# Cross-attention and a quantised feed-forward layer: contexts in pairs of batches, last 64 channels on two halves of TensorE's rows

## The chip, the core and the metric

The kernel runs on one core of a Trainium2 chip. The time is the device time of one execution in microseconds (us). Before the change three runs took 351.82, 351.85 and 353.21 us, median 351.85. The engines are named as the profile names them: PE is TensorE's matmul, PEld its weight load, DVE is VectorE, ACT is ScalarE, POOL is GpSimd, SP is SyncE, which only issues transfers here. A letter q (SPq) marks an engine's queue.

## What is computed

There are 32 batches of 128 tokens with 256 channels (x), and for each batch a context of 128 tokens with 192 channels.  Cut to what matters:

```python
x = x + cross_attention(layernorm(x), ctx)      # 16 heads of 16 channels, f32
#   q = ln(x) @ Wq + bq ; k = ctx @ Wk + bk ; v = ctx @ Wv + bv
#   softmax(clip(q k^T / 4)) v, then @ Wo + bo
x = x + ffn(layernorm(x))                       # 256 -> 704 -> 256
#   inputs, weights and the hidden layer are rounded to 8-bit steps;
#   h = silu(gate) * up ; the scale of x and of h is one maximum over all batches
```

Since the scale of the feed-forward layer's input is a maximum over all 32 batches, the attention of every batch has to end before the feed-forward layer starts.

## The kernel before

The attention is a software pipeline with one step per batch, written out in `step(b)` of each engine. Every engine runs its own instructions in the order in which the code issues them, and waits on counting semaphores (`act_km`, `pe_v`, ...). There is no scheduler: the order around the change is the order of the calls in each `step`.

In step b TensorE (`step`, from L574) turns the row maxima of batch b (`turn_shifts`, L512), projects batch b-3's attention (`project_out`, L483), turns the normalised rows of batch b+2 (`turn_rows`, L472), computes the shifted scores of b (L530, 16 matmuls of 32 rows) and the plain scores of b+1 (L501, 8 matmuls of 32 rows), weighs the values of b-1 (L550, 16 matmuls onto 32 columns each), and then does the projections: keys of b+2 (`project_keys`, L434 and L436), queries of b+2 (L450) and values of b+1 (`project_values`, L461 and L462). All of these are f32, and each f32 matmul shows as two MATMUL instructions in the trace. The 192 context channels are split into 128 and 64; a row of ones below the 64 carries the bias of keys and values, so that the second part has 65 rows.

PSUM has four banks of scores (`ps_s`) and four more, A to D, that change tenants: the four tiles of shifted scores, then weighted values (A), keys (B), queries (C) and values (D). `tenant` waits until the one before has been read.

ScalarE (`step`) copies the turned rows (L787), takes the negative part of the four tiles (`negative`, four Relus, L746), does the first half's Exp (L752), evacuates keys (L781, two copies that mask even and odd heads), queries (L763) and values (L772), and does the second half's Exp (L752). VectorE (`step`) takes the row maximum of the scores (L1037, 2.3 us), clamps it into `shifts` (L1049, 128x16), transposes the weighted values of b-2 (L1125), forms `qa` (L1062) from queries and turned shifts, adds the residual (L1182), clips the second half's Exp of b-1 (L1072), transposes back (L1134) and takes statistics; extra work on the feed-forward weights is hung onto chosen steps (MAXIMA, ROUNDED; on ScalarE SCALED). GpSimd clips the first half's Exp (L938), does small parts of both layer norms, divides the attention, adds the output bias to x (L996) and forms `ka` from the keys (L930).

The steps run from b = -6 to 30; those below 0 fill the pipeline. `last_batches` does batch 31. Filler matmuls (`keep_busy`, L402) stand before the pipeline, at step 0 and around the last batch.

Of the kernel before, what the change touches and what calls it, by code (L numbers as in the profile page):

```python
# [22 lines left out]
P = 128  # L23
# [74 lines left out]
def xattn_ffn(nc, x, ctxT, Wq, Wk, Wv, Wo, vectors, w_gate, w_up, w_down, consts, out):  # L98
    with ExitStack() as stack:
# [6 lines left out]
        def sem(name):  # L106
# [7 lines left out]
        evenodd = sb("evenodd", [P, 2])  # L114
        own_rows = sb("own_rows", [P, 2])
# [41 lines left out]
            "consts_in vectors_in wk_in wq_in wv_in wo_in ctx0_in ctx1_in x0_in x1_in wg_in wu_in wd_in out0_done out1_done "  # L157
            "pe_s pe_m pe_st pe_pv pe_k pe_xt pe_v pe_q pe_wo "
            "dve_init dve_max dve_m dve_qa dve_clip dve_o dve_rc dve_at dve_divided dve_x1 dve_st1 dve_st2 dve_mv1 dve_mv2 "
# [11 lines left out]
        with ExitStack() as phase_a:  # L171
            def sba(name, shape, dt=F32):
                return phase_a.enter_context(nc.sbuf_tensor(name, shape, dt))

            ctx = [sba(f"ctx{k}", [P, 2, S]) for k in range(2)]
            wq = sba("wq", [P, KC, C])
# [16 lines left out]
            km = [sba(f"km{k}", [P, KC, 2, S]) for k in range(2)]  # L193
# [5 lines left out]
            vaug = [sba(f"vaug{k}", [P, H, 32]) for k in range(2)]  # L199
# [17 lines left out]
        with ExitStack() as phase_b:  # L217
# [60 lines left out]
        early = (LATE - 1) % 2  # L278
        late_o = ka[early][:, :, :, :].rearrange("p c e t -> p (c e t)").rearrange("p (h r) -> p h r", h=H)
        late_attn = km[early][:, 0, :, :].rearrange("p e t -> p (e t)").rearrange("p (h d) -> p h d", h=H)  # L280
        late_attnT = km[early][:, 1, :, :]
# [4 lines left out]
        MAXIMA = {0: [(0, m) for m in range(6)], 1: [(1, 0), (1, 1)], 2: [(1, 2)], 3: [(1, 3)], 4: [(1, 4)], 5: [(1, 5)]}  # L286
# [39 lines left out]
        NINIT = 9  # L326
        NCONST = 6

        @block.sync
        def _(eng):  # L330
# [14 lines left out]
            def load_ctx(b):  # L345

                wait(eng, s["pe_v"], (b - 2).count())
                src = b.rows(ctxT)
                eng.dma_start(ctx[b.par][:, 0:1, :], src[:, 0:P, :].rearrange("o c t -> c o t")) \
                   .then_inc(s[f"ctx{b.par}_in"], 16)  # L350
                eng.dma_start(ctx[b.par][0:CK2, 1:2, :], src[:, P:CK, :].rearrange("o c t -> c o t")) \
                   .then_inc(s[f"ctx{b.par}_in"], 16)

            def step(b):
# [4 lines left out]
                if (b + 2).there():  # L359
                    load_ctx(b + 2)  # L360

                if b.i is None and b.c == 0:
                    gate_or_up_load(eng, w_up, wu_f, "wu_in")
# [34 lines left out]
        def _(eng):  # L398
# [26 lines left out]
            def project_keys(b):  # L425
                n = b + 2
                if not n.there():
                    return
# [1081 lines left out]
```

## Time and profile before

| what | value |
|---|---|
| median of three runs | 351.85 us |
| the profiled execution | 352.74 us, its span 350.8 us |
| PE busy | 324.6 us, 93% of the span |
| DVE busy | 317.5 us, 91% |
| ACT busy | 277.3 us, 79% |
| POOL busy | 246.8 us, 70% |
| first turned shifts (batch 0) | 14.48 us after the span's start |
| last turned shifts (batch 31) | 243.91 us |
| chain that ended last | PE 52%, DVE 24%, ACT 10%, issue 9% |

The span is the time between the first and the last instruction of the profiled execution; 1.9 us lie around it. Busy times overlap between engines, so that they don't add up to the span. Between the first and the last turned shifts lie 31 steps in 229.4 us, 7.4 us each; the rest of the span is the start and the feed-forward layer. "The chain that ended last" follows the program back from its last instruction, at each step to what released it.

### The profile page before, as it was taken

What the parts mean: (1) busy time and instruction counts of PE and PEld (TensorE: products, weight loads), DVE (VectorE), ACT (ScalarE), POOL (GpSimd) and SP (SyncE); (2) the same over time, 40 slices, a digit from 0 to 9 for tenths busy, and PEclk for the clock granted to TensorE, in tenths of its full rate; (3) what the DMA queues carried; (4) which work ended last, traced back from release to release, by engine and by line L of the source; (5) the groups of instructions that cost most, each with busy time, mean ns of one, the idle gap of its engine ahead of it and who ended that gap; (6) DMA issues with size and microseconds to landing.
All of it is one profiled execution on the core that took longest, in us unless ns stands there. A gap on an engine that the chain in (4) does not pass through costs nothing.

```text
span 350.8 us, 10842 instructions
## 1 busy us (share of the span) xinstructions
PE 324.6 (93%) x3992; PEld 243.0 (69%) x3999; DVE 317.5 (91%) x633; ACT 277.3 (79%) x525; POOL 246.8 (70%) x419
## 2 busy tenths in 40 slices
PE   7889999999999899999999999999869999987995
PEld 4668787877888678888888888886724443444552
DVE  3789999999999999999899999999977899999997
ACT  3388877898887898888888879886919999929980
POOL 4856688998889799889989899866424575721341
PEclk9999999999999999999999999999989999999999
DMA  6634011110011110011100100000000000000445
GB/s 180 180 111 140 29 34 47 31 29 28 28 36 47 27 31 29 29 34 49 29 28 29 36 17 15 14 13 2 2 0 3 0 3 0 2 0 1 152 149 179
DMA packets 19759, 15.70 MB, mean 45 GB/s; under 512 B 2426, under 2 KB 19452, under 8 KB 19708
## 3 DMA queue, kind: packets, MB, share of 16 engines
q1 hardware_dynamic: 18704, 14.16, 13.3%
q10 hardware_dynamic: 1004, 0.86, 0.9%
q8 instruction: 32, 0.52, 0.6%
q14 instruction: 19, 0.16, 0.1%
HBM read 10.82 MB, written 4.19 MB: 43 GB/s over the span
## 4 chain that ended last, share of the span: by engine, by line
PE 52%; DVE 24%; ACT 10%; issue 9%; DMA 2%; POOL 1%; DVEq 0%; POOLq 0%; ACTq 0%
PE ps_g L530 6%; PE ps_s L501 6%; PE ps_g L550 6%; PE ps_g L450 6%; DVE mx L1037 5%; PE ps_s L483 4%; PE ps_g L434 4%; PE ps_g L436 3%; PE ps_g L461 3%; ACT Hb L875 3%; PE ps_g L462 3%; PE ps_g L402 3%; DMA out<-y 2%; PE ps_g L662 2%; DVE qa L1062 2%
## 5 line engine op out<-in xcount | busy, mean ns | idle before, releaser
L746 ACT ACTIVATE pT<-ps_g 128x512 f32<-128x512 f32 x126 | 65.1, 604 | 22.8 <-PE ps_g L530 22.7
L1037 DVE TENSOR_REDUCE mx<-ps_s 128x16 f32<-128x2048 f32 x32 | 73.3, 2290 | 3.8 <-PE ps_s L501 3.2
L752 ACT ACTIVATE pT<-pT 128x1024 f32<-128x1024 f32 x63 | 67.4, 1070 | 0.0
L1021 POOL TENSOR_TENSOR Hb<-Hb,upc 128x512 f32<-128x512 f32 x23 | 29.0, 1276 | 24.1 <-ACT upc L881 15.3
L938 POOL TENSOR_SCALAR pT<-pT 128x1024 f32<-128x1024 f32 x31 | 32.3, 1041 | 17.6 <-ACT pT L752 16.2
L530 PE MATMUL ps_g<-qa,ka 32*128 32x128 f32 x1024 | 37.5, 282 | 3.1 <-issue 2.3
L530 PEld LDWEIGHTS ps_g<-qa,ka 32*128 32x128 f32 x1024 | 32.2, 186 | 9.0 <-issue 8.9
L501 PE MATMUL ps_s<-km,qT 32*128 32x256 f32 x512 | 34.6, 379 | 3.3 <-ACT xhT L787 2.5
L450 PE MATMUL ps_g<-xhT,wq 128*128 128x128 f32 x256 | 33.9, 275 | 0.6 <-ACT xhT L787 0.6
L550 PE MATMUL ps_g<-pT,vaug 128*32 128x128 f32 x992 | 33.5, 276 | 0.0
L930 POOL TENSOR_TENSOR ka<-km,spare_row 128x512 f32<-128x512 f32 x32 | 33.5, 1046 | 0.0
L483 PE MATMUL ps_s<-wo,attnT 128*128 128x256 f32 x124 | 32.0, 381 | 0.8 <-DVE attnT L1134 0.8
L550 PEld LDWEIGHTS ps_g<-pT,vaug 128*32 128x32 f32 x992 | 25.2, 109 | 10.1 <-ACT pT L746 9.9
L450 PEld LDWEIGHTS ps_g<-xhT,wq 128*128 128x128 f32 x256 | 31.1, 191 | 0.8 <-issue 0.8
L968 POOL TENSOR_TENSOR attn<-o,rc 128x256 f32<-128x256 f32 x31 | 19.6, 631 | 16.4 <-DVE rc L1127 16.4
L781 ACT ACTIVATE km<-ps_g,evenodd 128x256 f32<-128x256 f32 x64 | 26.9, 472 | 3.6 <-PE ps_g L436 3.6
L1062 DVE SCALAR_TENSOR_TENSOR qa<-qT,own_rows,ps_s 128x256 f32<-128x256 f32 x64 | 26.0, 448 | 3.9 <-PE ps_s L512 3.7
L434 PE MATMUL ps_g<-ctx,wk 128*128 128x128 f32 x128 | 28.0, 301 | 0.3 <-ACT pT L746 0.3
L978 POOL TENSOR_TENSOR rstd<-vareps,minus_half 128x1 f32<-128x1 f32 x30 | 28.0, 934 | 0.0
L875 ACT ACTIVATE Hb<-ps_g,gate_scale 128x512 f32<-128x512 f32 x40 | 27.6, 726 | 0.3 <-PE ps_g L662 0.2
L501 PEld LDWEIGHTS ps_s<-km,qT 32*128 32x128 f32 x512 | 24.6, 186 | 4.4 <-issue 3.3
L1026 POOL TENSOR_TENSOR y<-y,X 128x512 f32<-128x512 f32 x7 | 8.9, 1270 | 25.9 <-DVE y L1433 25.9
(179 smaller groups left out, 820.2 us busy)
## 6 DMA issues: line engine op xcount, KB each, us to landing
X<-in_x SPq DMA_DIRECT2D x32, 128.0 KB, 2.3
out<-y SPq DMA_DIRECT2D x15, 256.0 KB, 2.4
ctx<-in_ctxT SPq DMA_DIRECT2D x32, 64.0 KB, 1.8
ctx<-in_ctxT SPq DMA_DIRECT2D x32, 32.0 KB, 2.0
wd_f<-in_w_down SPq DMA_DIRECT2D x1, 704.0 KB, 4.4
wg_f<-in_w_gate SPq DMA_DIRECT2D x1, 640.0 KB, 4.4
wu_f<-in_w_up SPq DMA_DIRECT2D x1, 640.0 KB, 4.5
wq<-in_Wq ACTq DMA_DIRECT2D x1, 256.0 KB, 4.2
```

Source lines behind the costliest of these rows:

```text
L434: eng.matmul(BANK_B[:, c * P:(c + 1) * P], wk[:, 0, c * P:(c + 1) * P], ctx[n.par][:, 0, :], start=True, stop=False)
L450: mm = eng.matmul(BANK_C[:, c * P:(c + 1) * P], wq[:, k, c * P:(c + 1) * P], xhT[:, k, :], start=(k == 0), stop=(k == KC - 1))
L483: mm = eng.matmul(bank[:, 0:C], attnT[:, k, :], wo[:, k, :], start=(k == 0), stop=(k == KC - 1))
L501: mm = eng.matmul(ps_s[:, w, 2 * c * P:2 * (c + 1) * P], qT[b.par][rows, c, :], km[b.par][rows, c, :, :].rearrange("p e t -> p (e t)"), st ...
L530: mm = eng.matmul(bank[:, j * P:(j + 1) * P], ka[b.par][rows, c, e, :], qa[rows, c, e, :], start=True, stop=True)
L550: mm = eng.matmul(strips[32 * j:32 * j + 32, w // 2, w % 2], vaug[m.par][:, head(w, j), :], pT[m.par][:, w, j * P:(j + 1) * P].rearrange(" ...
L746: eng.activation(pT[b.par][:, w, :], STRIPS[w], ACT.Relu, scale=-1.0).then_inc(s["act_neg"], 1)
L752: eng.activation(tiles, tiles, ACT.Exp, scale=-1.0).then_inc(s["act_exp"], 1)
L875: eng.activation(hidden(g, m), ps_gate[i % 2][:, :], ACT.Silu, scale=gate_scale[:, m:m + 1]) \
L930: eng.tensor_tensor(ka[n.par][:, :, :, :], km[n.par][:, :, :, :], row, ALU.add).then_inc(s["pool_ka"], 1)
L1037: eng.tensor_reduce(mx[:, :, :], ps_s[:, :, :].rearrange("p w (j t) -> p w j t", j=4), AX.X, ALU.max).then_inc(s["dve_max"], 1)
L1062: rows = eng.scalar_tensor_tensor(out=qa[:, :, e, :], in0=qT[b.par][:, :, :], scalar=own_rows[:, e:e + 1], in1=shift, op0=ALU.mult, op1=AL ...
```

## The change

The context is loaded and projected by pairs of batches. A pair's keys are made in two chunks of 128 output channels, each for both batches at once (256 columns); one chunk is made per step, three steps ahead. Scores of either batch need both chunks. Values are still made per batch, one step earlier than before. The last 64 context channels are loaded twice, onto rows 0 to 63 for the values and rows 64 to 127 for the keys, and the two matmuls on them stand next to each other. The row of ones is gone: the key bias is added by ScalarE while it copies (`bias=`), and the value bias goes through Wo into the output bias (`spread_bias`), which GpSimd adds to x later (`with_bias`), in two for one in steps 9 to 12. Queries now stand ahead of keys on TensorE and on ScalarE. The first pair's keys and the first two values are done in steps -2 and -1. There are twice as many buffers of keys (`kms`) and values (`vaug`). The maxima of the second weight are taken one step later, `wo` is loaded one step earlier and `w_up` one later, and four of the eight filler matmuls ahead of the last batch are gone.

TensorE, end of a step, from weighing the values to the next turned shifts; before:

```order
L550 MATMUL ps_g<-pT,vaug 32x4x32 x16
L434 MATMUL ps_g<-ctx,wk 128x128
L436 MATMUL ps_g<-ctx,wk 128x128
L434 MATMUL ps_g<-ctx,wk 128x128
L436 MATMUL ps_g<-ctx,wk 128x128
L450 MATMUL ps_g<-xhT,wq 128x128 x4
L461 MATMUL ps_g<-wv,ctx 128x256
L462 MATMUL ps_g<-wv,ctx 128x256
L512 MATMUL ps_s<-consts_sb,shifts 128x128 x2
```

Here keys are four matmuls of 128 columns, then queries, then values. After:

```order
L601 MATMUL ps_g<-pT,vaug 32x4x32 x16
L510 MATMUL ps_g<-xhT,wq 128x128 x4
L456 MATMUL ps_g<-ctx,wk 128x256
L466 MATMUL ps_g<-wv,ctx 128x256
L461 MATMUL ps_g<-ctx_tail,wk 128x256
L469 MATMUL ps_g<-wv,ctx_tail 128x256
L563 MATMUL ps_s<-consts_sb,shifts 128x128 x2
```

The queries have moved ahead, keys are two matmuls of 256 columns, and their second part (L461) stands between the two parts of the values (L466 and L469).

TensorE at the start, from its first work on batch 0 to that batch's scores; before:

```order
L472 MATMUL ps_s<-consts_sb,xh 128x128 x2
L434 MATMUL ps_g<-ctx,wk 128x128
L436 MATMUL ps_g<-ctx,wk 128x128
L434 MATMUL ps_g<-ctx,wk 128x128
L436 MATMUL ps_g<-ctx,wk 128x128
L450 MATMUL ps_g<-xhT,wq 128x128 x4
L501 MATMUL ps_s<-km,qT 128x256 x8
```

The turned rows (L472) come first and one batch's keys lie between them and the queries. After:

```order
L456 MATMUL ps_g<-ctx,wk 128x256
L461 MATMUL ps_g<-ctx_tail,wk 128x256
L456 MATMUL ps_g<-ctx,wk 128x256
L461 MATMUL ps_g<-ctx_tail,wk 128x256
L521 MATMUL ps_s<-consts_sb,xh 128x128 x2
L510 MATMUL ps_g<-xhT,wq 128x128 x4
L552 MATMUL ps_s<-kms,qT 128x256 x8
```

Both key chunks of the first pair now stand ahead of the turned rows (L521), and nothing stands between these and the queries (L510).

ScalarE in one step, from the Relus to the next copy of turned rows; before:

```order
L746 ACTIVATE pT<-ps_g 128x512 x4
L752 ACTIVATE pT<-pT 128x1024
L781 ACTIVATE km<-ps_g,evenodd 128x2x128 x2
L763 ACTIVATE qT<-ps_g,vectors_sb 128x128 x2
L772 COPY vaug<-ps_g 128x16x16
L752 ACTIVATE pT<-pT 128x1024
L787 COPY xhT<-ps_s 128x256
```

The keys (L781) are copied before queries and values. After:

```order
L811 ACTIVATE pT<-ps_g 128x512 x4
L817 ACTIVATE pT<-pT 128x1024
L828 ACTIVATE qT<-ps_g,vectors_sb 128x128 x2
L849 ACTIVATE kms<-ps_g,evenodd_bk,evenodd 128x2x128 x2
L837 COPY vaug<-ps_g 128x16x16
L817 ACTIVATE pT<-pT 128x1024
L856 COPY xhT<-ps_s 128x256
```

The queries (L828) come first, and the keys (L849) stand directly ahead of the values (L837) and the second Exp.

The diff, cut to its core:

```diff
-            "B": [("T1", 0, "act_neg", 4, 2), ("K", 2, "act_km", 2, 2)],
+            "B": [("T1", 0, "act_neg", 4, 2), ("K", 3, "act_km", 2, 2)],
...
-            "D": [("T3", 0, "act_neg", 4, 4), ("V", 1, "act_v", 1, 1)],
+            "D": [("T3", 0, "act_neg", 4, 4), ("V", 2, "act_v", 1, 1)],
...
-        MAXIMA = {0: [(0, m) for m in range(6)], 1: [(1, 0), (1, 1)], 2: [(1, 2)], 3: [(1, 3)], 4: [(1, 4)], 5: [(1, 5)]}
+        MAXIMA = {0: [(0, m) for m in range(6)], 2: [(1, 0), (1, 1)], 3: [(1, 2)], 4: [(1, 3)], 5: [(1, 4)], 6: [(1, 5)]}
...
+        def keys_read(b):
+            return 4 * (b.c // 2) + 4
...
+            def load_ctx(n):
+                k = n // 2
+                wait(eng, s["pe_v"], n - 2)
+                done = s[f"ctx{k % 2}_in"]
+                eng.dma_start(ctx[k % 2][:, :, :], ctxT[n:n + 2, 0:P, :].rearrange("b c t -> c b t")).then_inc(done, 16)
+                for half in (0, CK2):
+                    eng.dma_start(ctx_tail[k % 2][half:half + CK2, :, :],
+                                  ctxT[n:n + 2, P:CK, :].rearrange("b c t -> c b t")).then_inc(done, 16)
...
                 if b.i is None and b.c == 0:
+                    load_bv()
+                    load_wo()
+                if b.i is None and b.c == 1:
                     gate_or_up_load(eng, w_up, wu_f, "wu_in")
...
-            def project_keys(b):
...
-                for c in range(KC):
-                    eng.matmul(BANK_B[:, c * P:(c + 1) * P], wk[:, 0, c * P:(c + 1) * P],
-                               ctx[n.par][:, 0, :], start=True, stop=False)
-                    mm = eng.matmul(BANK_B[:, c * P:(c + 1) * P], wk[0:CK2 + 1, 1, c * P:(c + 1) * P],
-                                    ctx[n.par][0:CK2 + 1, 1, :], start=False, stop=True)
-                mm.then_inc(s["pe_k"], 1)
+            def begin_keys(n, bank):
+                k, c = n.c // 2, n.c % 2
+                eng.wait_ge(s[f"ctx{k % 2}_in"], 48 * (k // 2) + 48)
+                eng.matmul(bank[:, 0:2 * S], wk[:, 0, c * P:(c + 1) * P], ctx[k % 2][:, :, :].rearrange("p b t -> p (b t)"),
+                           start=True, stop=False)
+            def end_keys(n, bank):
+                k, c = n.c // 2, n.c % 2
+                eng.matmul(bank[:, 0:2 * S], wk[CK2:P, 1, c * P:(c + 1) * P],
+                           ctx_tail[k % 2][CK2:P, :, :].rearrange("p b t -> p (b t)"),
+                           start=False, stop=True).then_inc(s["pe_k"], 1)
+            def begin_values(n, to):
+                eng.matmul(to, ctx[n.c // 2 % 2][:, n.par, :], wv[:, 0, :], start=True, stop=False)
+            def end_values(n, to):
+                eng.matmul(to, ctx_tail[n.c // 2 % 2][0:CK2, n.par, :], wv[0:CK2, 1, :],
+                           start=False, stop=True).then_inc(s["pe_v"], 1)
...
+            def project_keys_and_values(b):
+                keys, values = b + 3, b + 2
...
+            def spread_bias():
+                eng.wait_ge(s["wo_in"], 128)
+                eng.wait_ge(s["dve_bv"], 1)
+                for k in range(KC):
+                    mm = eng.matmul(BANK_SPARE[:, 0:C], bv_wide[:, k, :], wo[:, k, :], start=(k == 0), stop=(k == KC - 1))
+                mm.then_inc(s["pe_bias"], 1)
...
                 turn_rows(b)
+                if b.c == 2:
+                    spread_bias()
                 shifted_scores(b)
                 scores(b + 1)
                 weigh(b)
-                project_keys(b)
                 project_queries(b)
-                project_values(b)
+                project_keys_and_values(b)
...
-                keep_busy(BANK_B, wg_q[:, 1, 0:P], wg_q[:, 0:2, 0:C], 8)
+                eng.wait_ge(s["act_neg"], prev.count(4, 4))
+                keep_busy(BANK_B, wg_q[:, 1, 0:P], wg_q[:, 0:2, 0:C], 4)
...
+                    eng.activation(kms[k % 2][:, :, c, e, :], bank[:, 0:2 * S].rearrange("p (b t) -> p b t", b=2),
+                                   ACT.Identity, scale=evenodd[:, e:e + 1], bias=evenodd_bk[:, c, e:e + 1]) \
                        .then_inc(s["act_km"], 1)
...
+            def with_bias(b):
+                if b < 2 or b > 29:
+                    return []
+                return [b - 2] if b < 9 else [2 * b - 11, 2 * b - 10] if b < 13 else [b + 2]
...
+                if b.c == 2:
+                    eng.wait_ge(s["pe_bias"], 1)
+                    eng.wait_ge(s["vectors_in"], 16)
+                    eng.tensor_tensor(bo_all[:, :, :], BANK_SPARE[:, 0:C].rearrange("p (o c) -> p o c", o=1),
+                                      bo_sb[:, :, :], ALU.add).then_inc(s["dve_bo"], 1)
```

## Rows read from the trace of the kernel before

**Rows 1.** The chain that ended last, one quiet step (start us, us, what).
```profile
153.74 0.42 PE ps_g L434 x2
154.16 0.22 PE ps_g L436 x2
...
154.83 0.89 PE ps_g L450 x8
155.72 0.43 PE ps_g L461 x2
156.16 0.43 PE ps_g L462 x2
...
159.03 0.87 PE ps_s L501 x16
...
160.91 0.42 PE ps_g L434 x2
```

**Rows 2.** Timeline, same step (start us, us, engine, line, out<-in [idle before]).
```profile
150.66 1.01 PEld L530 LDWEIGHTS ps_g<-qa,ka 32*128 32x128 f32 x32 [0.17 <-issue]
...
151.92 2.06 ACT L746 ACTIVATE pT<-ps_g 128x512 f32<-128x512 f32 x4 [0.79 <-PE ps_g L530]
...
153.84 1.08 ACT L752 ACTIVATE pT<-pT 128x1024 f32<-128x1024 f32 x1
...
155.02 1.04 POOL L938 TENSOR_SCALAR pT<-pT 128x1024 f32<-128x1024 f32 x1
...
155.59 0.50 DVE L1049 TENSOR_SCALAR shifts<-mx 128x16 f32<-128x16 f32 x1
...
156.09 0.68 DVE L1125 STREAM_TRANSPOSE o<-ps_g 128x512 f32<-128x512 f32 x1
...
156.97 0.79 DVE L1062 SCALAR_TENSOR_TENSOR qa<-qT,own_rows,ps_s 128x256 f32<-128x256 f32 x2
...
157.83 1.01 PEld L530 LDWEIGHTS ps_g<-qa,ka 32*128 32x128 f32 x32 [0.17 <-issue]
```

**Rows 3.** Timeline of VectorE in step 14, a step with weight work before it.
```profile
119.18 0.19 DVE L1049 TENSOR_SCALAR shifts<-mx 128x16 f32<-128x16 f32 x1
```

**Rows 4.** Timeline of TensorE in the down projection, 128 and 64 rows.
```profile
327.54 0.27 PE L723 MATMUL ps_g<-wdT,hq 128*128 128x256 bf16 x1
327.74 0.28 PE L724 MATMUL ps_g<-wdT,hq 64*128 64x256 bf16 x1
327.95 0.39 PE L723 MATMUL ps_g<-wdT,hq 128*128 128x256 bf16 x2
```

**Rows 5.** Timeline, same step as Rows 2: ScalarE's evacuations and VectorE's clip.
```profile
154.87 0.84 ACT L781 ACTIVATE km<-ps_g,evenodd 128x256 f32<-128x256 f32 x2
...
156.63 0.37 ACT L772 COPY vaug<-ps_g 128x256 f32<-128x256 f32 x1 [0.24 <-PE ps_g L462]
...
156.90 1.06 ACT L752 ACTIVATE pT<-pT 128x1024 f32<-128x1024 f32 x1
...
158.22 0.68 DVE L1072 TENSOR_SCALAR pT<-pT 128x1024 f32<-128x1024 f32 x1
```

**Rows 6.** The chain that ended last, from the start to step 1.
```profile
8.78 1.15 PE ps_s L501 x16
...
11.27 0.38 ACT xhT L787
...
13.78 0.86 PE ps_g L402 x2
14.64 0.23 PE ps_s L512 x2
...
21.98 0.79 issue
```

**Rows 7.** Timeline ahead of the last batch.
```profile
242.28 0.98 DVE L1049 TENSOR_SCALAR shifts<-mx 128x16 f32<-128x16 f32 x1
...
243.91 0.38 PE L512 MATMUL ps_s<-consts_sb,shifts 128*128 128x128 f32 x2
```

More of the change, by code:

```diff
@@ L175, in xattn_ffn @@
             ctx = [sba(f"ctx{k}", [P, 2, S]) for k in range(2)]
+            ctx_tail = [sba(f"ctx_tail{k}", [P, 2, S]) for k in range(2)]
             wq = sba("wq", [P, KC, C])
@@ L407, in _ @@
             eng.wait_ge(s["consts_in"], 16)
-            eng.wait_ge(s["dve_init"], 2)
             def tenant(b, name, bank):
@@ new lines, in first_keys @@
+            def first_keys():
+                eng.wait_ge(s["wk_in"], 32)
+                for n, bank in ((Ix(0), BANK_B), (Ix(1), BANK_D)):
+                    begin_keys(n, bank)
+                    end_keys(n, bank)
+            def project_keys_and_values(b):
+                keys, values = b + 3, b + 2
+                if keys.there():
+                    tenant(b, "K", "B")
+                    begin_keys(keys, BANK_B)
+                if values.there():
+                    tenant(b, "V", "D")
+                    begin_values(values, BANK_D[:, 0:C])
+                if keys.there():
+                    end_keys(keys, BANK_B)
+                if values.there():
+                    end_values(values, BANK_D[:, 0:C])
@@ L452, in project_queries @@
                 mm.then_inc(s["pe_q"], 1)
-            def project_values(b):
-                n = b + 1
-                if not n.there():
-                    return
-                tenant(b, "V", "D")
-                if n.i is None and n.c == 0:
-                    eng.wait_ge(s["wv_in"], 32)
-                eng.matmul(BANK_D[:, 0:C], ctx[n.par][:, 0, :], wv[:, 0, :], start=True, stop=False)
-                eng.matmul(BANK_D[:, 0:C], ctx[n.par][0:CK2 + 1, 1, :], wv[0:CK2 + 1, 1, :],
-                           start=False, stop=True).then_inc(s["pe_v"], 1)
             def turn_rows(b, bank=BANK_XT):
@@ L489, in scores @@
                     return
-                wait(eng, s["act_km"], b.count(2, 2))
+                eng.wait_ge(s["act_km"], keys_read(b))
                 wait(eng, s["act_q"], b.count())
@@ L790, in step @@
                 n = b + 2
+                if b.c == -2:
+                    keys(Ix(0))
+                    rows(n)
+                    keys(Ix(1), BANK_D)
+                    queries(n)
+                    return
+                if b.c == -1:
+                    rows(n, BANK_A[:, :])
+                    queries(n)
+                    keys(b + 3)
+                    eng.wait_ge(s["pe_v"], 2)
+                    values(b + 1)
+                    values(b + 2, BANK_D[:, C:])
+                    return
                 if n.there():
-                    if n.i is None and n.c == 1:
-                        rows(n, BANK_A[:, :])
-                    else:
-                        rows(n)
+                    rows(n)
                 for w in range(4):
@@ L799, in step @@
                 if n.there():
-                    keys(n)
                     queries(n)
-                if (b + 1).there():
-                    values(b + 1)
+                if (b + 3).there() and b.c >= 0:
+                    keys(b + 3)
+                if n.there():
+                    values(n)
                 exps(b, 1)
@@ L1029, in _ @@
         def _(eng):
-            for k in range(2):
-                eng.memset(ctx[k][CK2:CK2 + 1, 1, :], 1.0).then_inc(s["dve_init"], 1)
             def row_max(b):
```

138 lines of the change are left out of this document (82 added, 56 removed).

## The prediction

> **What bounds the kernel now.** I read the chain of waits first, because TensorE is busy 93% of the span and the change takes work off TensorE. In a quiet step (no weight work) the chain lies on TensorE without a break: the key projection starts at 153.74 and the next one at 160.91, so a step is 7.17 us, and its own keys, queries and values take 0.42 + 3 × 0.22 + 0.89 + 0.43 + 0.43 = 2.83 of that [rows 1]. The reader could stop here and call the step TensorE-bound.
>
> The timeline of the same step shows a second round of the same length [rows 2]. All times below count from the weight load of the shifted scores at 150.66. ScalarE starts its four Relus at 1.26, the first Exp at 3.18; GpSimd clips that Exp's result from 4.36 to 5.40; VectorE's tiny `shifts` operation, 128x16, starts at 4.93 and ends at 5.43, with the clip. It takes 0.50 here and 0.19 in a step where no clip runs beside it [rows 2, 3]. Then come the transpose at 5.43, `qa` from 6.31 to 7.10, and the next weight load of the shifted scores at 7.17. Every link follows the one before within 0.1 us except where `shifts` waits out the clip. So two rounds of 7.17 us lie side by side: TensorE's sum of work, and shifted scores → Relus → Exp → GpSimd clip → `shifts` → `qa` → shifted scores. Only the first contains the projections that the change touches. No key, query or value operation stands ahead of the first Exp in ScalarE's step, before or after the change.
>
> **The change part by part.**
>
> TensorE in a quiet step. Removed: the 2.83 above. In it the first matmul pair of the keys costs 0.42 instead of 0.22: it follows matmuls on a quarter of the columns, and the 0.20 is the price of entering another tile shape with 128 columns of f32 weights [rows 1]. Added: queries, now first and paying that 0.20, 1.09; the first 128 channels of the key chunk and of the values, each 256 columns like a value matmul, 2 × 0.43; the two last-64-channel matmuls, 0.43 if they overlap on the two row halves and 0.86 if not; and two more entries, into half rows and back out. Overlap I take as given: 16 score matmul instructions of 256 columns on four row groups take 0.87 where one full-row pair takes 0.43, four abreast [rows 1]. The entry has two neighbours. Going between 128 and 64 rows in the down projection, starts are 0.20 and 0.21 apart where neighbours of one shape are 0.11 apart, so 0.10 each way with bf16 weights [rows 4]; the f32 row says 0.20. I take 0.20, the row with the same weight type and width, and keep 0 (hidden wherever TensorE waits anyway) to 0.20. Sum: 1.09 + 0.86 + 0.43 + 2 × 0.20 = 2.78, 0.05 less than before; at 0.10 it is 0.25 less, at 0 it is 0.45 less, without overlap 0.38 more.
>
> The Trainium skill's page "TensorEngine Tiling (Array Packing)", Overview, promises up to 2× for a contraction of at most 64; by that rule alone the step would lose 0.43. The same page, Tiling Modes, Key Properties, says that changing the tiling mode drains the engine. The trace agrees with the second by the gaps of 0.10 and 0.20 above, and with both the sum is the 0.05.
>
> ScalarE in a quiet step. The key copy no longer runs while TensorE does queries and values; it waits for the last-64 matmul. TensorE reaches that end at 3.08 + 1.09 + 0.86 + 0.20 + 0.43 = 5.66, so the copy starts at about 5.70. Before, the value copy started at 5.97 and the second Exp at 6.24, 0.27 later [rows 5]. Now 0.80 of key copy (0.84, ends overlapping) comes first: the second Exp starts at 5.70 + 0.80 + 0.27 = 6.77, 0.53 later, and ends at 7.83. Who waits for it is VectorE's clip, which stood at 7.56 with 0.26 to spare after that Exp's end at 7.30 [rows 5]; it goes to about 7.90. Queued behind it on VectorE are the transpose back, two statistics, the row maximum and `shifts`. From this clip to the next `shifts` is 158.22 to 155.59 + 7.17, 4.54 [rows 2, 5]; then 0.19 if unhindered [rows 3], and 1.74 from the end of `shifts` to the shifted scores [rows 2]. Two steps therefore take at least 7.90 + 4.54 + 0.19 + 1.74 = 14.37, or 7.18 each. If VectorE, now later, meets a GpSimd operation as `shifts` meets the clip, up to 0.5 is added over two steps, 0.25 each. I take 0.10 per step, for the 26 or so steps between the start and the end: +2.6, bounds 0 and +6.5. The round through GpSimd stays at 7.17, so TensorE's 0.05 (or 0.25) gives nothing back.
>
> The start. Before, scores of batch 0 begin at 8.78, after one batch's keys (1.08 as in a quiet step) and with the copy of the turned rows hidden beside them; the first `shifts` transposes are at 14.64 [rows 6]. Now both chunks of the pair come ahead: four matmuls of 0.43 and three further entries between shapes plus one back, 4 × 0.20, 2.52 in place of 1.08, +1.45; and nothing covers the copy of the turned rows, 0.38 with 0.2 on its sides [rows 6], +0.6. Then, ahead of the same transposes, TensorE does a key chunk and two batches' values: three leading parts 1.29, one overlapped tail 0.43, one alone 0.43, four entries 0.80, 2.95 in place of 1.94, +1.0. VectorE has its `shifts` long ready by then, and the filler matmuls of 0.86 stay [rows 6]. Sum +3.05, say 3.1, bounds +2.2 (entries at half price, and what lies there besides) and +4 (the bias of the keys, fetched in pieces of four bytes, comes late and holds ScalarE's first copy).
>
> Step 2. Spreading the bias adds two matmul pairs of 0.43 on TensorE; the chain has 0.79 in which TensorE stood before the shifted scores of step 1, and step 2 is like it [rows 6], so 0.1 is left. VectorE waits for them and adds one operation of half the size of `qa`'s pair, 0.4, then may wait for `w_up`, which is issued a step later behind sixteen small transfers. I take +0.8, bounds 0 and +2. Adding the bias to x for two batches in steps 9 to 12 I cost at nothing: GpSimd's clip then starts about 0.7 later, at 5.1, and lets `shifts` at 4.93 go first; if `shifts` is later, the clip holds it up by up to 0.7, four times.
>
> The end. The last turned `shifts` are ready at 243.26, but TensorE takes them at 243.91, behind eight filler matmuls and the last values [rows 7]. Four fillers and the values are gone: −0.6, which the link to `shifts` allows.
>
> Sum: 3.1 + 2.6 + 0.8 − 0.6 = +5.9 on the profiled execution's 352.74 (span 350.8, 1.9 around it). The runs' median is 351.85, 0.9 lower, so I forecast 357.8.
>
> **The rivals.**
>
> TensorE is the bound and the round through GpSimd gives way (faster). For it: the chain lies on TensorE without a break [rows 1]. Against: the links above. It decides where entries cost 0.10 or less and VectorE's `shifts` slips ahead of the clip: steps of 6.90 rather than 7.17, 26 × 0.27 = 7.0 less, and the 2.6 falls away: 357.8 − 9.6 = 348.2.
>
> Nothing gained, little lost. The start costs 2.2, step 2 hides, quiet steps take 7.12 since the clip on VectorE is not late after all: 2.2 − 0.6 − 1.3, 352.1.
>
> The halves do not overlap, because the two passes of one f32 matmul follow each other on one half. Then a step takes 0.38 more, less what TensorE stood idle, say 0.3: 26 × 0.3 + 3.1 + 0.8 = 11.7, 363.6. The score rows speak against it; two groups may differ from four.
>
> **How the numbers follow.** Forecast 0.56 (its own range 354 to 361), faster rival 0.20, even 0.14, no overlap 0.10. A measurement here can tell 0.5%, 1.8 us, from no change. Faster: 0.20 plus 0.01 of the even case, 0.21. Same: the rest of the even case and 0.04 of the forecast's low end, 0.17. Slower: 0.62. The range runs from 349.0 to 362.8: it leaves out the better part of the faster rival and a little over half of the no-overlap case.
>
> **What would show it.** The last-64 pairs: starts of keys and values within 0.05 of each other, or 0.43 apart; and the gap before them and after, 0.1 or 0.2. A quiet step: 7.17 to 7.3, with `shifts` still ending with GpSimd's clip or VectorE's clip waiting for ScalarE's second Exp; a step under 7.1 breaks the forecast, and shows which of the two rounds was the real one. The start: scores of batch 0 near 10.9 and first turned `shifts` near 17.7 instead of 8.78 and 14.64. The end: last turned `shifts` within 0.1 of their being ready.

## The result, and where the time went

The changed kernel takes 376.12 us (median of 4 runs, 374.82 to 377.51) beside 352.53 for the kernel before (4 runs): a ratio of 1.066, 95% interval 1.063 to 1.069. Where the executions of one kernel fall into two groups, as those of experiment 1 do (355.2 to 356.4 and 363.0 to 363.1), its ratio is that of the faster group. The forecast was 357.8 and the range ended at 362.8. The direction was right; the loss, 23.6, is four times the 5.9 forecast.

The span of the profiled execution is 373.1, 22.3 more than before. Three marks on TensorE's timeline split it, the first turned `shifts` (14.48 before, 24.20 now), the last (243.91 and 266.92) and the end: the start lost 9.7, the 31 steps between lost 13.3, and what follows gained 0.7. This last part takes 106.2 to 107.0 in the profiles of both kernels and of all the variants below, so its 0.7 is not put down to the change. From the page of the profile after:

```profile
span 373.1 us, 10614 instructions
...
PEclk9589999999999999999999999999999999999999
...
L849 ACT ACTIVATE kms<-ps_g,evenodd_bk,evenodd 128x256 f32<-128x256 f32 x64 | 32.7, 561 | 30.0 <-PE ps_g L461 30.0
...
L552 PE MATMUL ps_s<-kms,qT 32*128 32x256 f32 x512 | 37.4, 403 | 12.9 <-ACT xhT L856 6.7
...
L1157 DVE TENSOR_SCALAR pT<-pT 128x1024 f32<-128x1024 f32 x32 | 24.2, 755 | 12.7 <-ACT pT L817 12.7
```

Three groups of which the like hardly waited before (3.6 in all for the key copies, the most of the three) now wait for 12 to 30 in all. ScalarE waits 30.0 for the last-64 matmuls of the keys (L461) before it can copy keys. The score matmuls (L552) wait 12.9, and what ended 6.7 of it by the profile's account is ScalarE's copy of the turned rows (`xhT`, L856); most of the rest stands as "issue", and the quiet step below shows it. VectorE's clip (L1157) waits 12.7 for the second Exp (L817). And the second of the 40 slices has a TensorE clock of 5 tenths.

**A quiet step.** The chain of the kernel after, one step of 7.64 (it was 7.17 in [rows 1]); columns are start, length, what:

```profile
193.71 1.15 PE ps_s L552 x16
194.85 1.01 PE ps_g L601 x32
195.87 1.09 PE ps_g L510 x8
196.95 0.43 PE ps_g L456 x2
197.39 0.43 PE ps_g L466 x2
197.82 0.41 PE ps_g L461
...
198.45 0.37 PE ps_s L563 x2
...
199.96 1.17 PE ps_g L581 x32
201.13 0.21 issue
201.34 1.15 PE ps_s L552 x16
```

The chain looks like a TensorE chain with one hole, 0.21 ahead of the scores; and the scores after the hole take 1.15 in the chain, not the 0.87 of [rows 1]. Their weights begin to load 0.03 ahead of the first matmul, where it was 0.11 before, and no part of them lies beside the work ahead. What fills the hole stands in the timeline of ScalarE in the same step:

```profile
197.75 0.48 PE L461 MATMUL ps_g<-ctx_tail,wk 64*128 64x256 f32 x1
...
197.75 0.48 PE L469 MATMUL ps_g<-wv,ctx_tail 64*128 64x256 f32 x1
...
198.48 1.02 ACT L849 ACTIVATE kms<-ps_g,evenodd_bk,evenodd 128x256 f32<-128x256 f32 x2 [0.86 <-PE ps_g L461]
...
199.40 0.37 ACT L837 COPY vaug<-ps_g 128x256 f32<-128x256 f32 x1
...
199.65 1.07 ACT L817 ACTIVATE pT<-pT 128x1024 f32<-128x1024 f32 x1
...
200.61 0.38 ACT L856 COPY xhT<-ps_s 128x256 f32<-128x256 f32 x1
```

Read in order: the last-64 matmuls end at 198.44; ScalarE, idle 0.86 until then, copies keys, values, then does the second Exp, then copies the turned rows, until 200.99. The turned rows lie in one of the scores' own banks, and `scores` in the code waits for that copy (`act_xt`), before the change as after it; the weights of the scores load 0.32 after its end, at 201.31. That is a round: 1.15 + 1.01 + 1.09 + 0.43 + 0.43 + 0.62 on TensorE, then 0.04 + 0.92 + 0.25 + 0.96 + 0.38 on ScalarE and 0.35 to the scores, 7.63. It is the step.

**The start.** TensorE's timeline of the kernel after (start, busy time, operation, [idle before]):

```profile
6.68 0.67 PE L456 MATMUL ps_g<-ctx,wk 128*128 128x256 f32 x2 [1.57 <-DMA ctx_tail<-in_ctxT]
...
7.29 0.70 PE L461 MATMUL ps_g<-ctx_tail,wk 64*128 64x256 f32 x2
...
7.92 1.22 PE L456 MATMUL ps_g<-ctx,wk 128*128 128x256 f32 x2
...
14.31 2.09 PE L552 MATMUL ps_s<-kms,qT 32*128 32x256 f32 x16 [0.81 <-ACT qT L828]
...
24.20 0.38 PE L563 MATMUL ps_s<-consts_sb,shifts 128*128 128x128 f32 x2
```

TensorE, which before turned the rows of batch 0 at 5.44, now stands 1.57 for the second context tile. From 7.92 on the same matmul pair takes 1.22 where it took 0.67, and the scores 2.09 where before they took 1.15. The same view by stretches names the granted clock (the column after POOL), 0.50, of the two levels the one of 1.2 GHz:

```profile
10.00:13.00 3.00, 2.45 (x10) 1.86 (x10) 0.74 (x3) 1.30 (x3) 2.53 (x6) 0.50 0.52 161
13.00:16.00 3.00, 2.19 (x19) 1.51 (x17) 0.00 (x0) 0.63 (x2) 0.42 (x1) 0.50 0.81 234
```

### The profile page after: what moved, and what is told of

Read it like the earlier page. It is cut to its first block, busy times and chain, and to the rows that moved or that the text cites. A ratio compares the mean times of both kernels' runs of the same rounds, so it can differ in the third digit from the quotient of the medians.

```text
span 373.1 us, 10614 instructions
## 1 busy us (share of the span) xinstructions
PE 333.2 (89%) x3871; PEld 227.5 (61%) x3871; DVE 317.6 (85%) x636; ACT 279.7 (75%) x525; POOL 247.3 (66%) x421
## 4 chain that ended last, share of the span: by engine, by line
PE 59%; DVE 14%; ACT 13%; issue 8%; DMA 3%; POOL 2%; SPq 0%; DVEq 0%; ACTq 0%; POOLq 0%
PE ps_g L510 9%; PE ps_s L552 8%; PE ps_g L581 7%; PE ps_g L601 7%; PE ps_g L461 5%; PE ps_s L532 5%; PE ps_g L456 4%; PE ps_g L466 4%; ACT Hb L957 3%; PE ps_s L563 2%; DMA out<-y 2%; PE ps_g L727 2%; DVE mx L1122 2%; PE ps_s L733 2%; ACT xs L951 2%
## 5 line engine op out<-in xcount | busy, mean ns | idle before, releaser
L817 ACT ACTIVATE pT<-pT 128x1024 f32<-128x1024 f32 x63 | 67.7, 1077 | 0.0
L849 ACT ACTIVATE kms<-ps_g,evenodd_bk,evenodd 128x256 f32<-128x256 f32 x64 | 32.7, 561 | 30.0 <-PE ps_g L461 30.0
L552 PE MATMUL ps_s<-kms,qT 32*128 32x256 f32 x512 | 37.4, 403 | 12.9 <-ACT xhT L856 6.7
L510 PE MATMUL ps_g<-xhT,wq 128*128 128x128 f32 x256 | 38.8, 297 | 1.9 <-ACT xhT L856 1.1
L510 PEld LDWEIGHTS ps_g<-xhT,wq 128*128 128x128 f32 x256 | 32.6, 199 | 8.8 <-ACT pT L811 4.6
L552 PEld LDWEIGHTS ps_s<-kms,qT 32*128 32x128 f32 x512 | 25.4, 188 | 17.5 <-issue 17.4
L1019 POOL TENSOR_TENSOR ka<-kms,spare_row 128x512 f32<-128x512 f32 x32 | 35.1, 1096 | 0.2 <-ACT kms L849 0.2
L1157 DVE TENSOR_SCALAR pT<-pT 128x1024 f32<-128x1024 f32 x32 | 24.2, 755 | 12.7 <-ACT pT L817 12.7
L828 ACT ACTIVATE qT<-ps_g,vectors_sb 128x128 f32<-128x128 f32 x64 | 20.1, 365 | 17.8 <-PE ps_g L510 17.7
L1450 DVE TENSOR_REDUCE HMAX<-Hb 128x1 f32<-128x512 f32 (+1 forms) x30 | 26.6, 924 | 0.0
```

The costliest lines, as they stand in the source:

```text
L510: mm = eng.matmul(BANK_C[:, c * P:(c + 1) * P], wq[:, k, c * P:(c + 1) * P], xhT[:, k, :], start=(k == 0), stop=(k == KC - 1))
L552: mm = eng.matmul(ps_s[:, w, 2 * c * P:2 * (c + 1) * P], qT[b.par][rows, c, :], km[b.c % 4][rows, c, :, :].rearrange("p e t -> p (e t)"), ...
L817: eng.activation(tiles, tiles, ACT.Exp, scale=-1.0).then_inc(s["act_exp"], 1)
L849: eng.activation(kms[k % 2][:, :, c, e, :], bank[:, 0:2 * S].rearrange("p (b t) -> p b t", b=2), ACT.Identity, scale=evenodd[:, e:e + 1], ...
L1019: eng.tensor_tensor(ka[n.par][:, :, :, :], km[n.c % 4], row, ALU.add).then_inc(s["pool_ka"], 1)
```

## The experiments

Two readings of the quiet step were set against each other: **S**, the scores wait for the copy of the turned rows; **V**, VectorE waits for the second Exp with its clip, and everything behind it (row maximum, `shifts`) comes late. Both blame the Exp that now stands behind the copies.

**1. The second Exp ahead of the copies.** In the kernel after, ScalarE's step only:

```diff
                 if n.there():
                     queries(n)
+                exps(b, 1)
                 if (b + 3).there() and b.c >= 0:
                     keys(b + 3)
                 if n.there():
                     values(n)
-                exps(b, 1)
```

> ScalarE does its second Exp right after the query copies, ahead of the key and value copies. Theory S (a round through ScalarE sets the quiet step: scores, weighing, queries, keys and values, key copies, value copy, second Exp, copy of the turned rows, scores again, 7.64 us): the Exp of 1.07 falls into the 0.86 in which ScalarE waits for the keys, the round shrinks by about 0.85, the next bound is the old round of 7.17, so a quiet step is 7.15 to 7.30 and the whole about 364 (376.1 - 27 x 0.45). Rival T (TensorE's own sum with two more changes of tile shape is the bound): ScalarE's order does not matter, 376. Rival V (VectorE's clip of the second Exp is late): the same as S here, 364.

Measured: ratio to the kernel before 1.009 (1.006 to 1.013). The quiet step is 7.17 again, and the copy of the turned rows ends at 191.15, well ahead of the scores:

```profile
188.34 1.06 ACT L817 ACTIVATE pT<-pT 128x1024 f32<-128x1024 f32 x1
...
189.32 1.02 ACT L849 ACTIVATE kms<-ps_g,evenodd_bk,evenodd 128x256 f32<-128x256 f32 x2
...
190.78 0.37 ACT L856 COPY xhT<-ps_s 128x256 f32<-128x256 f32 x1 [0.18 <-PE ps_s L521]
...
191.79 1.07 PE L552 MATMUL ps_s<-kms,qT 32*128 32x256 f32 x16
```

So the place of one Exp accounts for 0.47 a quiet step and 14.7 over the 31 steps (first to last turned `shifts`: 228.1 here, 242.7 after). It does not tell S from V: both wait for that Exp.

**2. The copy of the turned rows ahead of the second Exp.**

```diff
                 if n.there():
                     rows(n)
+                    exps(b - 1, 1)
...
                     values(n)
-                exps(b, 1)
+                if not (n + 1).there():
+                    exps(b, 1)
```

> ScalarE copies the turned rows of the next step ahead of the second Exp of this one, so that the scores do not wait for that Exp, but VectorE's clip of it waits 0.4 to 0.6 longer. Theory S: the round through the scores loses 1.07 and the step falls to 7.2 to 7.4, the whole to 364 to 369. Rival V (VectorE's clip, waiting for the second Exp, sets the step over two steps): the step grows to 7.8 or more, the whole to 380 or more.

Measured 383.2 (one run), quiet step 7.81. The scores' wait is gone (0.8 in all where it was 12.9), and the step is longer. Its chain (start, length, what):

```profile
197.51 0.23 PE ps_s L521 x2
...
198.03 1.07 ACT pT L817
...
201.28 2.29 DVE mx L1124
...
203.77 0.21 DVE shifts L1136
...
204.02 0.44 PE ps_s L563 x2
```

The Exp now hangs on the rows that TensorE turns, and VectorE's clip, row maximum and `shifts` on the Exp. So S is not the only price of a late Exp: V's round is real, and with the Exp later still it sets a step of 7.81. In the kernel after it is S's that binds, by the chain above.

**3. Key copies without the bias.** If S's round is right, a link made shorter shortens the step by just that. The kernel after, with two filler matmuls at the start (experiment 6), and the bias of the keys left out:

```diff
-                                   ACT.Identity, scale=evenodd[:, e:e + 1], bias=evenodd_bk[:, c, e:e + 1]) \
+                                   ACT.Copy, scale=evenodd[:, e:e + 1]) \
```

> The kernel after with the two filler matmuls, and the key copies as ScalarE's Copy with a scale and no bias: the bias of the keys is left out. Theory S: if the form costs the difference from 561 to 472 ns, two copies are 0.18 shorter, and since they lie on the round the quiet step falls by just that, to 7.46, total 370.8 less 26 x 0.18, about 366. Rival: the copies are no link of the round (the second Exp waits for TensorE or the clip): copies shorter, step 7.64 still. If the layout of the two batches side by side and not the bias costs the 89 ns, copies stay at 561 and nothing is learned of the round.

Measured 366.31 (one run), quiet step 7.45, copies of 470 ns; with the bias it is 370.83, 7.64 and 561:

```profile
L850 ACT ACTIVATE kms<-ps_g,evenodd 128x256 f32<-128x256 f32 x64 | 26.8, 470 | 30.3 <-PE ps_g L461 30.3
```

The two copies are 0.18 shorter and the step is 0.19 shorter: the key copies are a link of the round, one for one. That speaks for S: V's round, as the prediction closes it, runs over two steps with one second Exp in it, and would have given half. It also shows what the bias costs where it was moved to: 91 ns a copy. The Trainium skill, page "ScalarE: Activation LUTs", section "What ACT_TABLE_LOAD costs", says that each pointer operand of a 128x1 shape adds about 93 ns to an activation; the two rows agree.

**4. Queries ahead of keys in the kernel before.**

```diff
                 weigh(b)
-                project_keys(b)
                 project_queries(b)
+                project_keys(b)
                 project_values(b)
```

with ScalarE's copies in the same order, from step 0 on.

> The kernel before with one part of the change alone: from step 0 on TensorE and ScalarE do queries ahead of keys; keys, values and buffers as they were. If the order alone delays ScalarE (rival O), the key copies now stand directly ahead of the values and the second Exp and the step grows by 0.3 or more, 360 or more. Theory S: keys of one batch are done at 5.1 after the weight load of the shifted scores, so that their copies end at 6.0, when the values are done anyway; the step stays 7.17 and the whole at 352 to 353.

Measured 353.41 (one run), quiet step 7.17. The order of the projections alone is harmless: the keys there end a values' length, 0.86, ahead of TensorE's end of the step, and their copies are the short ones.

**5. Both last-64 parts on one half of the rows.** On top of experiment 1 with the filler:

```diff
-                                     (wk[CK2:P, 1, :], Wk[P:CK, :], "wk_in"),
+                                     (wk[0:CK2, 1, :], Wk[P:CK, :], "wk_in"),
...
-                eng.matmul(bank[:, 0:2 * S], wk[CK2:P, 1, c * P:(c + 1) * P],
-                           ctx_tail[k % 2][CK2:P, :, :].rearrange("p b t -> p (b t)"),
+                eng.matmul(bank[:, 0:2 * S], wk[0:CK2, 1, c * P:(c + 1) * P],
+                           ctx_tail[k % 2][0:CK2, :, :].rearrange("p b t -> p (b t)"),
```

> As the run before, but the keys' last 64 channels are held and multiplied on the same half of the rows as the values', so that the two last-64 pairs cannot run abreast. If the overlap is what keeps TensorE's sum at 7.09, the sum becomes 7.09 + 0.43 = 7.52 and the quiet step 7.5, total about 366. If TensorE has 0.4 to spare in the step, it stays at 7.17 and the total within 1 of the run before.

Measured 363.23 (ratio 1.031, 1.026 to 1.035), quiet step 7.44 where the run beside it has 7.17. TensorE has no hole left in its chain:

```profile
187.02 0.63 PE ps_g L461 x2
187.65 0.43 PE ps_g L469 x2
188.08 0.37 PE ps_s L564 x2
```

One after the other they take 0.63 + 0.43, abreast 0.62 (0.41 + 0.21 in the chain of after). The overlap is real and worth 0.44 of TensorE's work a step. The step is 0.08 shorter than expected: without the 0.43 it would be 7.01, so the 7.09 taken as TensorE's own sum still held a small wait. The chains show where: the shifted scores take 1.10 here, and 1.17 with 0.01 of "issue" ahead of them in the 7.10 of experiment 8. What they wait for there is not shown.

**6. The start at full clock.** Two more filler matmuls ahead of the first keys, first in the kernel after, then with the Exp of experiment 1:

```diff
+                keep_busy(BANK_A, ones[:, :], vaug[0][:, :, :].rearrange("p h d -> p (h d)"), 2)
                 eng.wait_ge(s["wk_in"], 32)
```

> Two more filler matmuls (f32, 512 columns) at the start, after the first ones, so that TensorE does not stand for 1.57 us while the pair's context lands. Theory C (the stand makes TensorE's granted clock fall to half, and the start runs at half clock until 21.8): at full clock the work from 6.7 to the first turned shifts takes about 11.5, so these are at 18 to 18.5 instead of 24.2, and the whole is about 370. Rival D (the late landing of the context itself, and the keys and values of two batches, are the whole cost): the shifts come at 23 or later, 375 to 376.

> The kernel after, with ScalarE's second Exp ahead of the key and value copies and two filler matmuls ahead of the first keys. Theory S (a round through ScalarE sets the 7.64 of a quiet step: last-64 matmuls, key copies, value copy, second Exp, copy of the turned rows, scores): quiet steps of 7.17, as the first of the two edits gave alone, and first turned shifts at 20.1, as the second gave alone; 370.8 less 14.3 for the 31 steps, 356.5, and all runs alike, since the start no longer runs at half clock. Rival R (the runs of 355 and of 363 of the first edit have another cause than the clock at the start): again two groups of runs some 7 apart.

Measured 370.83 (ratio 1.050, 1.048 to 1.053) and 357.29 (1.013, 1.010 to 1.017), and in both all executions are within 1.7 of each other. The first turned `shifts` stand at 20.09 and 19.50, later than the 18 to 18.5 expected, mainly since the filler itself holds the keys:

```profile
8.43 0.70 PE L461 MATMUL ps_g<-ctx_tail,wk 64*128 64x256 f32 x2
...
13.24 1.15 PE L553 MATMUL ps_s<-kms,qT 32*128 32x256 f32 x16 [0.81 <-ACT qT L829]
...
20.09 0.38 PE L564 MATMUL ps_s<-consts_sb,shifts 128*128 128x128 f32 x2
```

The keys begin 1.2 later, at 7.91, and the start still ends 4.1 earlier: the halved clock cost 5.3 of the 9.7. The two edits add up to within 1.2: 370.83 less 14.7 is 356.1, and 357.29 was measured. The profile of experiment 1, an execution of 362.96, near the 364 expected there, has the halved speed too: its key pairs take 1.22, and its first turned `shifts` stand at 25.82.

**7. The start in another order**, on top of experiment 1:

```diff
+                        turn_rows(b)
+                        keep_busy(BANK_A, ones[:, :], vaug[0][:, :, :].rearrange("p h d -> p (h d)"), 1)
                         first_keys()
-                        turn_rows(b)
...
                 for n, bank in ((Ix(0), BANK_B), (Ix(1), BANK_D)):
                     begin_keys(n, bank)
+                for n, bank in ((Ix(0), BANK_B), (Ix(1), BANK_D)):
                     end_keys(n, bank)
```

and in step -1 the third key chunk ahead of the queries; no filler at step 0.

> The kernel after with the second Exp first, and the start in another order: rows of batch 0 turned ahead of the keys, with one filler matmul behind them, both first 128-channel key parts and then both last-64 parts, the third key chunk ahead of the queries of batch 1, and no filler at step 0. Theory S and the start's order: first turned shifts at about 16.4 in place of 20.1, steps 7.17, total 352.8. Rival: the start hangs on the arrival of the second context tile at 6.55 and on ScalarE's copies, so that the order gains under 1.5 of the 5.6 lost there at full clock: 355 or more.

Then the values of batch 0 moved ahead of the first scores, where TensorE waits for ScalarE, and a filler half as long:

```diff
                         project_queries(b)
+                        eng.wait_ge(s["wv_in"], 32)
+                        begin_values(b + 2, BANK_A[:, C:])
+                        end_values(b + 2, BANK_A[:, C:])
```

> The run with the new order of the start, and there the values of batch 0 moved into the 1.1 us in which TensorE waits for ScalarE ahead of the first scores, and the filler matmul ahead of the keys half as long. If TensorE's order of work is what is left of the start, the first turned shifts come at 15.9 in place of 17.6, steps stay at 7.17, total about 352.3. Rival: ScalarE's key copies hold the first scores wherever the values stand, and the filler was what kept the clock: 17.6 or later, 354 or more.

Measured 353.97 (1.004, 1.002 to 1.006) and 353.20 (1.002, 1.000 to 1.005), first turned `shifts` at 17.62 and 15.72. The first missed its 16.4: the filler ran at half speed and held the keys until 7.43, and ScalarE's four key copies, one behind the other until 11.05, hold the queries' copy. The second came out within 0.2 of the 15.9 expected. So all but 1.2 of the 9.7 could be had back without touching what the change computes.

**8. GpSimd's clip behind `shifts`.** With the Exp back in place a quiet step is 7.17, the old lock of [rows 2]. A wait on GpSimd takes it away, on top of the last run and, by itself, in the kernel before:

```diff
                 if b.c < B:
+                    if b.there():
+                        wait(eng, s["dve_m"], b.count())
                     clip(b - 1)
```

> As the run before, and GpSimd's clip waits until VectorE has written the shifts of the next batch, so that the two no longer run side by side. If the meeting of the two (0.5 to 0.6 for the shifts instead of 0.2) is what holds a quiet step at 7.17, it falls to TensorE's own 7.05 to 7.09, some 26 times 0.1, and the total to about 350. Rival: GpSimd, now later, hands over the turned batch or the spare keys late, and steps are 7.17 or longer.

> The kernel before with that one wait of GpSimd's clip for the shifts added, nothing else. If the kernel before stands with TensorE and the round through GpSimd side by side, as the prediction said, its quiet step falls from 7.17 only to TensorE's own 7.10 to 7.13 and the total by 1 to 2. Rival: TensorE is the sole bound there and the step stays 7.17.

Measured 351.07 (0.995, 0.993 to 0.998) and 353.87 (one run). Quiet steps fall to 7.10 and, in the kernel before, to 7.13; `shifts` takes 0.18 and the clip follows it:

```profile
190.10 0.18 DVE L1135 TENSOR_SCALAR shifts<-mx 128x16 f32<-128x16 f32 x1
...
190.38 1.04 POOL L1026 TENSOR_SCALAR pT<-pT 128x1024 f32<-128x1024 f32 x1 [0.93 <-DVE shifts L1135]
```

So TensorE and the round through GpSimd did stand side by side in the kernel before, 0.04 apart. But steps with weight work grew (7, 8, 14 and 15 by 4.7 together in the kernel after, 14 and 15 by 2.2 in the kernel before). That is read from one execution of each; the one of the kernel after took 354.6, the longest of ten by 2.5, so the others need not have grown as much.

**9. That wait only where it helps.** In the kernel after left out in steps 3, 6, 7, 13 and 14, in the kernel before in 13 and 14:

> As the run in which GpSimd's clip waits for the shifts, but without that wait in steps 3, 6, 7, 13 and 14, where VectorE's weight work met GpSimd's later operations (one 128x6 scaling took 2.06 there, and steps 7, 8, 14 and 15 were 4.7 longer together than without the wait). If that meeting is the whole loss, the steps return to 7.73, 7.28, 8.68 and 7.28 and the total falls by 4.5, to 346.5. Rival: the loss moves into the next weight steps, 349 or more.

> The kernel before with GpSimd's clip waiting for the shifts except in steps 13 and 14, where that cost 2.2. Quiet steps 7.13, total 353.87 less 2.2, about 351.7, 1 under the kernel before. What the run of the kernel after beside it is faster by is then what the change itself is worth once its two misplacements are undone: by the steps 31 x 0.04 plus the copied weights' steps (7.88 for 8.08 in four steps) and the end 0.6, less 1.3 at the start. Rival: the two are alike, and the change is worth nothing even so.

Measured 353.71 (1.003, 1.001 to 1.005) and 351.88 (0.998, 0.996 to 1.000). Steps 7 and 8 came back as expected; 14 and 15 got worse, 10.58 and 9.77. VectorE and GpSimd there:

```profile
116.20 2.87 DVE L1196 TENSOR_SCALAR wscale<-wscale 128x2 f32<-128x2 f32 x1
116.31 0.72 POOL L1085 TENSOR_TENSOR X<-X,bo_all 128x256 f32<-128x256 f32 x1
...
116.99 1.03 POOL L1018 TENSOR_TENSOR ka<-kms,spare_row 128x512 f32<-128x512 f32 x1
...
118.00 1.03 POOL L1026 TENSOR_SCALAR pT<-pT 128x1024 f32<-128x1024 f32 x1
```

A scaling of two columns takes 2.87 and ends with the third of three GpSimd operations that follow each other without a gap. So the next run keeps the clip's wait except in steps 7 and 14, and has GpSimd wait for the scales once, ahead of its bias addition:

```diff
-                    if b.there():
+                    if b.there() and b.c not in (7, 14):
                         wait(eng, s["dve_m"], b.count())
...
+                if b.c in (6, 13):
+                    eng.wait_ge(s["dve_wscale"], 2 if b.c == 6 else 4)
                 for k in with_bias(b.c):
```

> As the run in which GpSimd's clip waits for the shifts, without that wait in steps 7 and 14, where the shifts come late anyway, and with GpSimd's bias addition in steps 6 and 13 waiting until VectorE has written the scales of the weights. Theory: a small VectorE scaling is held for as long as GpSimd's operations follow each other without a gap (2.87 for a 128x2 scaling under three of them); given one gap it takes 0.2 to 0.4, steps 7, 8, 14 and 15 are then 7.7, 7.3, 8.7 and 7.3, the quiet steps stay at 7.10, and the total is about 347. Rival: the scaling is slow by its own account, and the four steps stay 4 to 9 longer: 351 or more.

Measured 350.01 (349.37 to 351.44), ratio 0.992, 0.989 to 0.995: faster than both kernels, though not clearly faster than experiment 8's 0.995 (0.993 to 0.998). The scaling, and TensorE behind it:

```profile
116.32 0.17 DVE L1198 TENSOR_SCALAR wscale<-wscale 128x2 f32<-128x2 f32 x1
...
117.15 0.73 POOL L1087 TENSOR_TENSOR X<-X,bo_all 128x256 f32<-128x256 f32 x1 [0.69 <-DVE down_diag L1202]
...
119.98 0.44 PE L564 MATMUL ps_s<-consts_sb,shifts 128*128 128x128 f32 x2 [0.95 <-DVE shifts L1137]
```

Of the four steps three came out as expected and step 14 lower (7.70, 7.28, 8.28, 7.28). The total of 347 was 3 too low, most likely because it takes the growth of experiment 8's profiled execution (354.6) off the median of its executions (351.07): 354.6 less 4.7 is 349.9, and the profiled one here took 349.7. The kernel before with its own clip moved stands at 0.998 (0.996 to 1.000), on another chip, each beside its own runs of the kernel before; the intervals do not touch, so with its order mended the change is worth some 0.6%. Not all of that is the change's own, since step 14 with its added wait on GpSimd takes 8.28 here and 8.67 there.

## Why the prediction was wrong

**The quiet step: +0.10 forecast, +0.47 measured.** The step that failed is "Who waits for it is VectorE's clip". The prediction had the late key copy and its reason, and its time if nothing else moves: the copy starting at 5.70 and the second Exp 0.53 later. (In the kernel after the copy starts at 6.24 of the step, 5.70 and the 0.54 by which the scores ahead of it come late and take longer.) It then followed one waiter out of two. Behind the Exp on its own queue stands the copy of the turned rows, and the scores wait for that copy. The numbers were there, in the same step of the kernel before that [rows 2] are from:

```profile
150.76 0.37 ACT L787 COPY xhT<-ps_s 128x256 f32<-128x256 f32 x1
...
151.55 0.78 PEld L501 LDWEIGHTS ps_s<-km,qT 32*128 32x128 f32 x16
```

The copy ends at 151.13 and the scores' weights load at 151.55; the link takes 0.32, so 0.10 was to spare. An Exp 0.53 later sends the copy 0.43 past it, a step of 7.60 by the prediction's own figures. (The prediction had the key copies at 0.84 for two; with their bias they take 1.02, by experiment 3.) The clip did wait, 12.7 in all, but off the chain. The wait stands in `scores` and the change does not touch it, so no list of changed lines leads to it. The view of waits of the kernel before has it (waited for: us in total, times, longest):

```profile
PE ps_s L501 <- ACT xhT L787: 2.5, 5, 0.7
```

Five waits, each right behind a scaling of weights on ScalarE, say that the link is tight already. The 31 steps lost 13.3 where +2.6 for the quiet steps and +0.8 for step 2 were forecast; the place of the Exp alone is worth 14.7 (experiment 1).

**The start: +3.1 forecast, +9.7 measured.** Its order of work was nearly right: from scores to turned `shifts` 6.85 against 5.70 at full clock, +1.15, where +1.0 was forecast; and the scores themselves, at full clock and without the filler's 1.2, come 3.2 later, of which the order of work is 2.0 where +2.05 was forecast. Two terms were missing, 1.2 and 5.3. The bounds of +2.2 and +4 held no stand of TensorE: the rows of batch 0 were TensorE's first work, ready at 5.44, and with the keys first it stood 1.57 for the second context tile and began 1.2 later. And the clock then fell, 5.3 by experiment 6. The upper bound had one late transfer in it, the keys' bias; that came at 7.44, ahead of the first key copy at 8.02, and cost nothing.

**TensorE's sum: -0.05 forecast.** The shortest quiet steps are 7.09 and 7.10 (experiments 1 and 8) for 7.13 before (experiment 8), -0.03 to -0.04. The work itself shrank more, to 1.09 + 0.86 + 0.62 + 0.15 = 2.72 from 2.83, and the small wait of experiment 5 takes 0.08 of that back. The entry into half rows cost the 0.20 taken, 0.63 for a pair instead of 0.43; leaving them 0.15 (L563 0.37, where the same pair had 0.22 before). The starts of the two halves' parts coincide within the 0.01 that the view shows, and experiment 5 prices the overlap. The rival "no overlap" fell by that, and the rival "TensorE is the bound" by the hole in its chain: a shorter sum gave nothing while a round of 7.64 stood over it.

**The tie of two rounds at 7.17** was right: experiment 8 takes one away and the kernel before goes only to 7.13.

**Step 2: +0.8 forecast, nothing measured.** Steps 1 to 3 take 7.12 and 7.10 in the run with Exp and filler (7.19 and 7.13 before). **The bias on x**, costed at nothing: in the same run steps 12 and 13 take 7.51 and 7.53 (7.18 and 7.17 before), +0.7 together, with `shifts` taking 0.88 beside GpSimd's clip; the prediction had named this ("if `shifts` is later, the clip holds it up by up to 0.7, four times") and priced it at nothing. Steps 9 and 10 gain 0.2 each. **The end: -0.6 forecast**, -0.5 measured (6.96 in place of 7.47).

## What to carry to other kernels

When an operation moves back in an engine's queue, list every instruction queued behind it and, for each, who waits, with the spare time of each link from the trace, until every branch ends at an engine that has time left; a bank of PSUM that two users share is such a link, and its wait stands in the code of the later user, which the change may not touch. Ahead of a start, ask of each engine's new first work when its data lands, since a stand there can cost the clock as well. And test a round link by link: shorten one link by a known amount and see whether the step follows one for one.

## What the runs showed of the hardware

A small VectorE operation does not slip in between GpSimd operations that follow each other without a gap: 2.87 instead of 0.17 for a scaling of 128x2 that met three of them. The Trainium skill, page "SBUF — State Buffer", section "Who interferes with whom", says that against a VectorE instruction in a two-port mode whoever issues first holds the shared pair of ports for the whole instruction and the other blocks. The blocking agrees, though whether this scaling is in such a mode is not shown; but here the wait went through three instructions, each of which begins behind VectorE's 116.20 in the trace.

TensorE's key pairs ran at half speed in the profile of experiment 1 from 6.72 on, while its record of the granted clock says 1.00 (the start of the kernel after has the same lengths at 0.50):

```profile
9.00 1.22 PE L456 MATMUL ps_g<-ctx,wk 128*128 128x256 f32 x2
```

The lengths of the rows, not the clock's record, decide there. The last pair of filler matmuls ahead of these keys is slow as well:

```profile
5.01 0.63 PE L428 MATMUL ps_g<-ones 128*128 128x128 f32 x2
```

The same pair takes 0.39, at 4.73, in the kernel after. So in this execution of experiment 1 TensorE was still slow when it stood 1.08 for the context, and stayed so; in the kernel after it was at full speed, stood 1.57, and its rows are at half speed from 7.92 on. Why the one start was at full speed sooner than the other is not settled.
